# Heads-of-16 attention: late VectorE items, laying transfers of two sequences, and the last routed norm moved

### What does this kernel compute?

```python
qkv = (x @ Wqkv).reshape(b, n, 3, H, HD)          # H = HD = 16
attn = jnp.einsum('bhqd,bhkd->bhqk', q, k) * SCALE
attn = jnp.where(mask[None, None], attn, jnp.float32(-1000000000.0))   # |i - j| <= 8; none in the cross-attention
attn = jax.nn.softmax(attn, axis=-1)
out = jnp.einsum('bhqk,bhkd->bhqd', attn, v)
...
def _layernorm(x, axis=-1, eps=1e-05):
    m = jnp.mean(x, axis=axis, keepdims=True)
    v = jnp.var(x, axis=axis, keepdims=True)
    return (x - m) / jnp.sqrt(v + eps)
```

### Which lines change?

VectorE no longer walks `n_order` but an order of its own: the low part of a fill, and that of the transposed values' output ("zt"), come behind the maximum of the next quad and ahead of its copy; the addition of the residual ("na") and the last norm step ("nb") come one quad later. The fills of keys and queries move one slot back (there are two empty slots behind "x" and none behind "q"). The tiles nQs and nKm have the sequences innermost but one, so one transfer lays two sequences; keys and queries have semaphores of their own, the keys' transfers are issued first, and in the first group as soon as the keys are out. ScalarE waits for the keys' transfers before it writes the next keys, and for the queries' before the next queries. The statistics and the norm of the last routed group run on VectorE behind the low part of the first group's queries.

```diff
--- before.py
+++ after.py
@@ -168,14 +168,14 @@
     r1c = r1.again()
     wA5 = pair(r1c, "wA5", [P, 1536])
     slots6 = [pair(r1c, f"w6_{i}", [P, 2 * RAW]) for i in range(2)]
-    n_Qs = r1c.place("nQs", [P, GB, PAIRS, S], F32R)
+    n_Qs = r1c.place("nQs", [P, PAIRS, GB, S], F32R)
     n_XB = r1c.place("nXB", [P, GB, D], F32)
 
 
     n_at = r2.end // 32 * 32 - 32 * KB - 2 * GB * H * ZW * 4
     n_end = Region(nc, n_at, r2.end - n_at)
     n_V = n_end.place("nV", [P, 2, GB, H, ZW], F32)
-    n_Km = n_end.place("nKm", [P, GB, PAIRS, 2, S], F32R)
+    n_Km = n_end.place("nKm", [P, PAIRS, 2, GB, S], F32R)
     wA4 = pair(r3, "wA4", [P, 2048])
     r3a = r3.again()
     bv1 = r3a.place("bv1", [P, H * 64], F32)
@@ -1334,8 +1334,11 @@
         ffn_groups(v, steps)
         residual(NG - 1)
         following()
-        norm_stats(NG - 1)
-        norm(NG - 1)
+
+        def last_norm():
+            norm_stats(NG - 1)
+            norm(NG - 1)
+        return last_norm
 
 
 
@@ -1346,7 +1349,7 @@
     NQUADS, NSEQS = NGG * NQ, NGG * GB
     NF, NK, NQF, NV = DC + 2 * DC + GB, DC, 2 * DC, 3 * DC
     ROWS = 6 * HD
-    LAID = 12 * 16
+    LAID = 6 * 16
     N = Stage()
     m = r2.again()
     N.Qc = pair(m, "nQc", [P, DC, GT])
@@ -1365,7 +1368,8 @@
     N.V, N.Km, N.Qs, N.XB = n_V, n_Km, n_Qs, n_XB
     N.s = signals("n", "g_full g_evac xt_hi qk_hi ct_hi ct_ready ctx_loaded s_full s_max p_ready pt_full pt_ready z_full "
                        "rec_done z_ready zt_full zt_hi zt_ready o_full r_done xb_ready ln_var rstd_ready x_done")
-    N.laid = [sem(f"n_laid{b}") for b in range(GB)]
+    N.q_laid = [sem(f"n_q_laid{j}") for j in range(2)]
+    N.k_laid = [sem(f"n_k_laid{j}") for j in range(2)]
     SB = (0, 1)
     TB, ZB5, EB = (2, 7), 3, 6
 
@@ -1377,7 +1381,7 @@
         return G * NF + f + 1
 
     def n_fills(G):
-        return [("x", (G, 0)), ("x", (G, 1)), None, ("k", (G, 0)), ("k", (G, 1)), ("q", (G, 0)), ("q", (G, 1)), None,
+        return [("x", (G, 0)), ("x", (G, 1)), None, None, ("k", (G, 0)), ("k", (G, 1)), ("q", (G, 0)), ("q", (G, 1)),
                 ("v", (G, 0)), ("v", (G, 1)), ("v", (G, 2)), ("v", (G, 3))]
 
     def n_order():
@@ -1393,24 +1397,62 @@
                 order.append(n_fills(G + 1)[k])
         return order
 
+    def n_order_vector():
+
+        order = [f for f in n_fills(0) if f]
+        late = []
+        for n in range(NQUADS + 12):
+            G, k = divmod(n, NQ)
+            steps = [("s", n)] if n < NQUADS else []
+            steps += late
+            if 0 <= n - 2 < NQUADS:
+                steps.append(("t", n - 2))
+            steps += [(kind, (n - at) // 4) for kind, at in (("zn", 6), ("na", 9), ("ns", 9), ("nb", 11))
+                      if (n - at) % 4 == 0 and 0 <= (n - at) // 4 < NSEQS]
+            late = [("zt", (n - 7) // 4)] if (n - 7) % 4 == 0 and 0 <= (n - 7) // 4 < NSEQS else []
+            if G + 1 < NGG and k < 12 and n_fills(G + 1)[k]:
+                late.append(n_fills(G + 1)[k])
+            order += steps
+        return order
+
     def n_sync(sp, beside):
         s = N.s
+        def lay(to, j, own, c, x, done):
+            seqs, tok = slice(2 * j, 2 * j + 2), slice(2 * j * S, (2 * j + 2) * S)
+            sp.dma_start(to[own, :, seqs, :].rearrange("e p b s -> e p (b s)").bitcast(F32),
+                         c[:, x, tok].bitcast(F32)).then_inc(done[j], 16)
+
+        def lay_keys(j):
+            for x in range(2):
+                for t in range(3):
+                    own = slice(HD * (3 * x + t), HD * (3 * x + t + 1))
+                    lay(N.Km[:, :, x, :, :], j, own, N.Kc[t // 2], x, N.k_laid)
+
+        def lay_queries(j):
+            for x in range(2):
+                for t in range(3):
+                    own = slice(HD * (3 * x + t), HD * (3 * x + t + 1))
+                    lay(N.Qs[:, :, :, :], j, own, N.Qc[t % 2], x, N.q_laid)
+
         for G in range(NGG):
-            for b in range(GB):
-                if b == 0:
-                    sp.wait_ge(s["g_evac"], n_filled(G, NQF + 1))
+            sp.wait_ge(s["g_evac"], n_filled(G, NK + 1))
+            sp.sem_inc(waited_sp, 1)
+            if G == 0:
+                lay_keys(0)
+                lay_keys(1)
+                sp.wait_ge(s["g_evac"], n_filled(G, NQF + 1))
+                sp.sem_inc(waited_sp, 1)
+                lay_queries(0)
+                lay_queries(1)
+            else:
+                for j in range(2):
+                    sp.wait_ge(s["s_full"], (G - 1) * NQ + 8 * j + 8)
                     sp.sem_inc(waited_sp, 1)
-                if G > 0:
-                    sp.wait_ge(s["s_full"], (G - 1) * NQ + 4 * b + 4)
-                    sp.sem_inc(waited_sp, 1)
-                tok = slice(b * S, (b + 1) * S)
-                for x in range(2):
-                    for t in range(3):
-                        own = slice(HD * (3 * x + t), HD * (3 * x + t + 1))
-                        sp.dma_start(N.Qs[own, b, :, :].bitcast(F32),
-                                     N.Qc[t % 2][:, x, tok].bitcast(F32)).then_inc(N.laid[b], 16)
-                        sp.dma_start(N.Km[own, b, :, x, :].bitcast(F32),
-                                     N.Kc[t // 2][:, x, tok].bitcast(F32)).then_inc(N.laid[b], 16)
+                    lay_keys(j)
+                    if j == 0:
+                        sp.wait_ge(s["g_evac"], n_filled(G, NQF + 1))
+                        sp.sem_inc(waited_sp, 1)
+                    lay_queries(j)
             if G in beside:
                 beside[G]()
             if G >= NG - 1 and G + 2 < NGG:
@@ -1509,8 +1551,9 @@
             G, k = divmod(n, NQ)
             b, q = divmod(k, 4)
             c = n_of(G)
-            if q == 0:
-                pe.wait_ge(N.laid[b], (G + 1) * LAID)
+            if q == 0 and b % 2 == 0:
+                pe.wait_ge(N.k_laid[b // 2], (G + 1) * LAID)
+                pe.wait_ge(N.q_laid[b // 2], (G + 1) * LAID)
             if n >= 2:
                 pe.wait_ge(s["p_ready"], n - 1)
             bank = ps[:, SB[n % 2], :]
@@ -1518,8 +1561,8 @@
                 nc.tensor.matmul(bank, identb[:, :], c.mask[:, :, :].rearrange("p a b -> p (a b)"), start=True, stop=False)
             for i in range(2):
                 p = 2 * q + i
-                last = nc.tensor.matmul(bank[:, i * 2 * S:(i + 1) * 2 * S], N.Qs[0:ROWS, b, p, :],
-                                        N.Km[0:ROWS, b, p, :, :].rearrange("p x t -> p (x t)"),
+                last = nc.tensor.matmul(bank[:, i * 2 * S:(i + 1) * 2 * S], N.Qs[0:ROWS, p, b, :],
+                                        N.Km[0:ROWS, p, :, b, :],
                                         start=c.mask is None, stop=c.mask is None or i == 1)
             last.then_inc(s["s_full"], 1)
 
@@ -1602,9 +1645,9 @@
             elif kind in ("k", "q"):
                 G, ch = i
                 c = n_of(G)
-                if kind == "k" and ch == 0 and G > 0:
-                    for b in range(GB):
-                        act.wait_ge(N.laid[b], G * LAID)
+                if ch == 0 and G > 0:
+                    for j in range(2):
+                        act.wait_ge((N.k_laid if kind == "k" else N.q_laid)[j], G * LAID)
                         act.sem_inc(waited_act, 1)
                 b_col = c.bk if kind == "k" else c.bq
                 bias = {} if b_col is None else {"bias": b_col[:, ch:ch + 1]}
@@ -1627,7 +1670,7 @@
         nc.vector.tensor_tensor(N.XT[1][:, ch, :], ps[:, G0 + (G * NF + ch) % 2, :], N.XT[0][:, ch, :].bitcast(F32),
                                 ALU.subtract).then_inc(s["g_evac"], 1)
 
-    def n_vector(v, link, begun, following):
+    def n_vector(v, link, begun, beside, following):
         s = N.s
 
         def lo_qk(G, kind, ch):
@@ -1683,12 +1726,14 @@
                                     ALU.subtract, ALU.mult).then_inc(s["x_done"], 1)
 
         B_ALL = B
-        for kind, i in n_order():
+        for kind, i in n_order_vector():
             if kind == "x":
                 if i[0] > 0 or not begun:
                     n_lo_x(v, *i)
             elif kind in ("k", "q"):
                 lo_qk(i[0], kind, i[1])
+                if kind == "q" and i == (0, 1):
+                    beside()
             elif kind == "v":
                 value(*i)
             elif kind == "s":
@@ -1892,14 +1937,14 @@
                 for ch in range(DC):
                     n_lo_x(v, 0, ch)
 
-            ffn_vector(v, link, start_n)
+            last_norm = ffn_vector(v, link, start_n)
             v.sem_inc(stage_done, 1)
 
             def start_m6():
                 v.wait_ge(prep_done, U_PAIR6)
                 mix_vector_start(v, M6)
 
-            n_vector(v, link, True, start_m6)
+            n_vector(v, link, True, last_norm, start_m6)
             v.sem_inc(stage_done, 1)
             mix_vector(v, M6)
             v.sem_inc(stage_done, 1)
```

### Where does the old version spend its time?

One profiled execution on the slowest core, in us unless ns is written; L12 is line 12 of the kernel. 1 busy time (PEld: TensorE's weight loads), 2 busy tenths in 40 slices (PEclk: granted clock), 3 DMA queues, 4 the chain that ended last, 5 costly groups with the idle time before them and its releaser, 6 DMA issues.

```text
span 1829.0 us, 28974 instructions
## 1 busy us (share of the span) xinstructions
PE 1721.1 (94%) x10896; PEld 1517.8 (83%) x10896; DVE 1095.8 (60%) x2394; ACT 590.5 (32%) x1395; POOL 113.3 (6%) x105
## 2 busy tenths in 40 slices
PE   6999999988999999989999689999998999999997
PEld 5888888877989999977777578888888888989896
DVE  6767667675555455565455457777777364444446
ACT  0312222132222222212223234444554344444443
POOL 1000000000000000020000203111111000000001
PEclk9999999998999999989999889998888799999999
DMA  5000000001111111000000132222322000000001
GB/s 197 1 24 1 13 12 12 35 1 57 35 34 35 33 34 33 29 1 29 30 0 1 39 97 70 70 75 74 100 69 60 12 12 24 24 23 23 23 23 46
DMA packets 71427, 69.00 MB, mean 38 GB/s; under 512 B 7712, under 2 KB 61216, under 8 KB 71200
## 3 DMA queue, kind: packets, MB, share of 16 engines
q1 hardware_dynamic: 71328, 67.72, 12.4%
HBM read 36.24 MB, written 2.10 MB: 21 GB/s over the span
## 4 chain that ended last, share of the span: by engine, by line
PE 60%; issue 16%; DVE 13%; SPq 6%; ACT 4%; DMA 1%; POOL 0%; DVEq 0%; POOLq 0%; ACTq 0%
PE ps L111 17%; PE ps L112 16%; PE ps L113 16%; SPq L1410 3%; SPq L1412 3%; PE ps L411 3%; PE ps L430 2%; DVE negm L1696 2%; ACT nPr L1616 2%; PE ps L419 1%; PE ps L1544 1%; DVE nPT L1700 1%; PE ps L440 1%; DVE X L917 1%; PE ps L407 1%
## 5 line engine op out<-in xcount | busy, mean ns | idle before, releaser
L898 DVE TENSOR_TENSOR m6hT_l<-m6h,m6hT_h 128x512 fp32r<-128x512 f32 x128 | 88.7, 693 | 189.9 <-ACT m6hT_h L804 189.7
L1616 ACT ACTIVATE nPr<-ps,negm 128x128 f32<-128x128 f32 x512 | 145.9, 368 | 165.5 <-DVE negm L1696 165.4
L900 DVE SCALAR_TENSOR_TENSOR m2hT_l<-ps,m2hT_h 128x512 fp32r<-128x512 f32 x128 | 88.4, 691 | 157.1 <-ACT m2hT_h L806 157.1
L806 ACT ACTIVATE m2hT_h<-ps 128x512 fp32r<-128x512 f32 x128 | 76.4, 597 | 281.6 <-PE ps L113 281.6
L1544 PEld LDWEIGHTS ps<-nV,nPT 128*128 128x128 f32 x1024 | 133.7, 204 | 36.3 <-issue 22.8
L1544 PE MATMUL ps<-nV,nPT 128*128 128x17 f32 x1024 | 135.4, 266 | 28.2 <-DVE nz L1663 14.5
L803 ACT ACTIVATE m6h<-ps,m6b 128x512 f32<-128x512 f32 x128 | 88.3, 690 | 220.0 <-PE ps L113 205.3
L495 ACT ACTIVATE a1Pr<-ps,negm 128x128 f32<-128x128 f32 x256 | 73.0, 368 | 260.1 <-DVE negm L559 260.1
L111 PE MATMUL ps<-w_h,m6hT_h 128*128 128x256 f32 x512 | 145.3, 284 | 1.4 <-DVE X L917 0.8
L112 PE MATMUL ps<-w_l,m6hT_h 128*128 128x256 f32 x512 | 145.5, 284 | 0.0
L113 PE MATMUL ps<-w_h,m6hT_l 128*128 128x256 f32 x512 | 145.5, 284 | 0.0
(11 more groups left out here) (269 smaller groups left out, 4313.9 us busy)
## 6 DMA issues: line engine op xcount, KB each, us to landing
nQs<-nQc_h SPq DMA_DIRECT2D x128, 64.0 KB, 2.7
nKm<-nKc_h SPq DMA_DIRECT2D x128, 64.0 KB, 2.6
raw<-in_w_e1i SPq DMA_DIRECT2D x9, 512.0 KB, 3.5
raw<-in_w_e1o SPq DMA_DIRECT2D x9, 512.0 KB, 3.5
raw<-in_w_e6i SPq DMA_DIRECT2D x9, 512.0 KB, 3.5
raw<-in_w_e6o SPq DMA_DIRECT2D x9, 512.0 KB, 3.5
raw<-in_w_a SPq DMA_DIRECT2D x8, 512.0 KB, 4.2
nQs<-nQc_l SPq DMA_DIRECT2D x64, 64.0 KB, 2.7
```

The lines of the kernel that those rows point to most:

```text
L806: nc.scalar.activation(c.hT[0][:, ch, :], ps[:, u % 2, :], ACT.Relu).then_inc(c.s["hi_ready"], 1)
L898: last = nc.vector.tensor_tensor(c.hT[1][:, ch, :], c.h32[:, u % 2, :], c.hT[0][:, ch, :].bitcast(F32), ALU.subtract)
L900: last = nc.vector.scalar_tensor_tensor(c.hT[1][:, ch, :], ps[:, u % 2, :], 0.0, c.hT[0][:, ch, :].bitcast(F32), ALU.max, ALU.subtract)
L1616: last = nc.scalar.activation(N.Pr[:, i % 4, j, :], ps[:, SB[i % 2], j * S:(j + 1) * S], ACT.Exp, bias=negm[:, i % 4, j:j + 1])
```

### How fast was the old version?

| | before |
|---|---|
| time, median of 3 | 1872.77 us (1837.56 to 1873.42) |
| the profiled execution | 1831.05 us, span 1829.0 us |
| PE / PEld busy | 1721.1 us (94%) / 1517.8 us (83%) |
| DVE / ACT / POOL busy | 1095.8 (60%) / 590.5 (32%) / 113.3 us (6%) |
| mean granted TensorE clock | 0.954 of full speed |

### What was predicted before the run?

TensorE runs nearly back to back, so outside the start only its waits and reduced clock can be won. 15 + 8 + 12 = 35 us, giving 1838 off the median, 1803 off the lowest; predicted 1824 us, 8 in 10 between 1788 and 1850.

### What happened to the run time?

Change in run time: +0.89%.

| | before | after |
|---|---|---|
| median of 34 executions | 1859.27 us | 1859.27 us |
| lowest and highest | 1829.58 to 1879.67 us | 1840.72 to 1876.53 us |
| ratio to before, with 95% interval | | 1.0089 (1.0063 to 1.0115) |
| the profiled execution | 1831.05 us | 1866.96 us, span 1864.8 us |

Ratios here compare only the executions within 1.5% of the fastest of their kernel, so this one can stand above 1 while the medians are equal: the change took the short executions away (under 1850 us were 12 of 34 before and 5 of 34 after). The forecast gain of 35 us did not come. The two profiled executions lie at opposite ends of their kernels' times, the one before near the shortest, the changed one near the longest, so what differs between them is larger than what differs between the kernels.

The account below looks back on a forecast made before the run.

Parts of the forecast that it names:

- The forecast gain of 35 us: Whole kernel: the sum of 15 us at the start, 8 us of waits in later groups and 12 us of clock.
- The start of the run: Laying of the first group: half the transfers, keys' begun near 1028.5, first scores near 1041; 15 us won.
- Moving the last routed norm: VectorE before the first laying: norm no longer ahead of the keys, so their transfers start about 2 us sooner, near 1028.5.
- Later groups, 8 us from fewer waits: Groups after the start: no wait of the keys' eviction at borders, maximum not held by the low part; 8 us.
- The clock, forecast as a gain of 12 us: TensorE's granted clock, 0.78 in the start and 0.85 in a later group: fuller work should keep it higher; 12 us.
- The price of the late items: VectorE's late items: no cost in the sum; slower only if over 0.1 us per each of 128 quads; near 1885, 0.05.
- The way to no gain that the prediction held strongest: Clock falls elsewhere equally, late low parts delay probabilities' copy; start's 15 us, less some, remain; about 1860; within 2% 0.45.
- The spread of the times: Times of the kernel before: three measured times lie 36 us apart, as much as the forecast sum.

### Why was the prediction wrong?

The main cause of the measured outcome: one of the late items, the addition of the residual, was moved into the quad in which VectorE also does the norm's statistics. With that addition alone put back by one quad the kernel took 1816.07 us, 1.6% less than the kernel before (ratio 0.984), where the change as made has a ratio of 1.009. With the addition alone late, and the other items of the sequence's end in their old places, it was 1.002. Most of this goes by way of TensorE's clock, as the next table shows.

Every execution has its span and its mean granted clock on record. For each kernel the pairs lie on a straight line, to within 1 to 3 us, that falls by 14 to 17 us for each hundredth of clock. So kernels can be compared at the same clock. They ran on different chips, but on each of three the kernel before gives 1852 to 1853 us at a clock of 0.94.

| kernel | executions | mean clock | mean span | span at clock 0.94, by the line |
|---|---|---|---|---|
| before (three chips) | 75 | 0.942 | 1848.7 us | 1852 us |
| changed | 36 | 0.930 | 1855.8 us | 1839 us |
| changed, VectorE on the old order | 12 | 0.940 | 1841.6 us | 1842 us |
| changed, old layout and transfers | 12 | 0.933 | 1854.4 us | 1845 us |
| changed, only the fills' low parts late | 12 | 0.950 | 1818.7 us | 1834 us |
| changed, residual addition put back | 7 | 0.950 | 1816.9 us | 1833 us |
| changed, only fills and addition late | 12 | 0.939 | 1844.0 us | 1842 us |

At equal clock the changed kernel is 13 us shorter than the kernel before. It then runs at a lower clock, and at 15 us for each hundredth that takes the gain away. (For the kernel before on the chip of the main comparison no clocks are on record. Its mean time there, 1856 us, fits a clock of 0.939 on the same line; against that the changed kernel's clock costs some 14 us.) Putting the addition back wins 6 us at equal clock, and about 32 us by the clock.

How the addition acts is seen in VectorE's rows of the changed kernel in its second group:

```profile
1120.67 0.69 DVE L1741 TENSOR_REDUCE negm<-ps 128x4 f32<-128x512 f32 x1 [1.06 <-PE ps L1564]
1121.27 0.41 DVE L1696 COPY nV<-ps 128x256 f32<-128x256 f32 x1
1121.61 0.68 DVE L1745 COPY nPT<-ps 128x512 f32<-128x512 f32 x1
1122.20 0.41 DVE L1713 TENSOR_TENSOR nr<-ps,nXB 128x256 f32<-128x256 f32 x1
1122.65 0.43 DVE L1718 BATCH_NORM_STATS2 stats<-nr 128x6 f32<-128x256 f32 x1
...
1123.52 0.68 DVE L1741 TENSOR_REDUCE negm<-ps 128x4 f32<-128x512 f32 x1
...
1125.33 0.42 DVE L1706 TENSOR_TENSOR nz<-ps,nrec 128x256 f32<-128x256 f32 x1
```

The addition (nr) stands between the copy of the probabilities and the statistics; from the copy's start to the next maximum's it is 1.91 us, and the normalised values (nz) start 4.66 us behind the first maximum. With the items of the sequence's end at their old quads, and only the fills' low parts late, the same stretch reads:

```profile
1117.86 0.69 DVE L1741 TENSOR_REDUCE negm<-ps 128x4 f32<-128x512 f32 x1 [0.76 <-PE ps L1564]
1118.47 0.41 DVE L1696 COPY nV<-ps 128x256 f32<-128x256 f32 x1
1118.80 0.68 DVE L1745 COPY nPT<-ps 128x512 f32<-128x512 f32 x1
1119.40 0.42 DVE L1718 BATCH_NORM_STATS2 stats<-nr 128x6 f32<-128x256 f32 x1
...
1120.38 0.69 DVE L1741 TENSOR_REDUCE negm<-ps 128x4 f32<-128x512 f32 x1
...
1122.19 0.42 DVE L1706 TENSOR_TENSOR nz<-ps,nrec 128x256 f32<-128x256 f32 x1
```

1.58 and 4.33 us: with the late addition the normalised values come a third of a microsecond later. It is so throughout: over the sequences at full clock the median from the first maximum to the normalised values is 4.66 us in each kernel with the late addition, 4.2 and 4.3 in the two with the fills late and the addition in its old quad, and 4.05 in the kernel before. TensorE needs the normalised values before it may overwrite their bank with the next sequence's products. How late shows best where the clock is mostly held, in the last group with the unneeded wide matmul added to the cross-attention of both kernels. The changed kernel:

```profile
1380.15 1.04 PE L1589 MATMUL ps<-nV,nPT 128*128 128x17 f32 x8 [0.71 <-DVE nz L1708]
```

and the kernel before:

```profile
1391.05 1.04 PE L1546 MATMUL ps<-nV,nPT 128*128 128x17 f32 x8 [0.25 <-issue]
```

0.71 us of idleness, ended by the normalised values, for 0.25 that no other engine ended. At full clock the fourth quad of a sequence took 2.9 us in the self-attention groups of the changed kernel and 2.5 in the kernel before. Not all of this is the addition's, since with it put back that quad still took 2.7 us, and the first quad is shorter by some 0.2 us in the changed kernel. So the direct cost of the addition's place is the 6 us of the table, or the 9 us between its two kernels with only the fills late, without and with the late addition. The rest came by way of the clock. TensorE's rows of the changed kernel, at the end of the seventh group:

```profile
1367.08 0.96 PE L1587 MATMUL ps<-nV,nPT 128*128 128x17 f32 x8
...
1368.58 0.60 PE L1574 MATMUL ps<-ident,nPr 128*128 128x128 f32 x4
1370.10 1.64 PE L1587 MATMUL ps<-nV,nPT 128*128 128x17 f32 x8 [0.92 <-DVE nz L1706]
```

TensorE waits 0.92 us for the normalised values, and from there on everything takes its half-clock time: eight products 1.64 us for 0.96. All ten falls of the clock between 1095 and 1380 us came within 3 us behind such a wait, of 0.7 to 1.8 us. Two of them lasted long, 34 and 92 us; windows inside them:

```profile
1370.40:1462.40 92.00, 87.95 (x406) 86.05 (x406) 49.42 (x106) 29.96 (x96) 6.15 (x8) 0.50 0.21 32
1271.50:1305.40 33.90, 33.90 (x159) 33.61 (x159) 18.71 (x40) 12.96 (x42) 2.92 (x4) 0.50 0.52 86
```

A quad of scores, transposes and products takes 1.6 us at full clock and 3.0 at half. The kernel before has ten falls too in its like stretch, none longer than 10.2 us, 51 us together; in the changed kernel they last 191 us together. So in these two executions it is not the number of the falls but their length that differs. Long falls are not the late addition's alone: one execution with VectorE on the old order had one of 75 us, and the slowest with the addition put back one of 72. By the mean clocks of the table they are rarer there. That the clock carries the loss is also shown by adding work: with an unneeded matmul of 512 columns in each quad of the cross-attention the changed kernel took 1836.48 us at the median instead of 1859.27 (ratio to the kernel before on the same chip 0.999 instead of 1.009), its last four groups 180.1 us instead of 207.0, with 48 us of half clock instead of 141.

That two items stacked in one quad do the harm, and not the addition's lateness by itself, is argued from the rows above and not shown: no run moved the statistics one quad later along with the addition.

Point by point:

- The start of the run, forecast at 15 us as the surest term. The mechanism was right, the size wrong. The first group fell from 56.0 to 40.3 us, but the first scores came at 1049.2 us, not at 1041, since the large transfers need 3.4 to 10.8 us to land where 2.5 were assumed; the eviction of the next keys followed at 1060.0 and not at 1052. What was left is 9.9 us at the start of the second group (1.0 of them from the stages ahead), and with VectorE on its old order the first group was 46.4 us: part of this is the late items' and not the laying's.
- Moving the last routed norm was to give about 2 us. With the old transfers and the moved norm the queries were ready for laying at 1027.3 us instead of 1033.1 in the profiled executions, of which 3.5 us lie already in the stages ahead; some 2 us are right there. In the changed kernel itself the keys' transfers began at 1028.2 us, not at the forecast 1026.5.
- Later groups, 8 us from fewer waits. With the fills alone late the self-attention groups behind the first took 128.2 us against 136.9 before; their clock was 0.99 against 0.96, so about half of this is clock. At equal clock the late fills are worth some 9 us in the whole kernel (1842 to 1834 us in the table), so the mechanism and its size are right. The late addition spends 6 to 9 us of them again.
- The clock, forecast as a gain of 12 us on the grounds that fuller work keeps it higher. This step failed, and with its sign: the mean granted clock is 0.930 instead of 0.939 to 0.942, a loss of 14 to 19 us. TensorE was busy for 51.20 of 51.20 us in the last group and had half clock throughout. Half clock followed a wait of under 1 us, and then held although no wait followed in that group. The Trainium skill, "TensorE: Matmul & The Clock Gate", section "A second HAM failure mode: psum-queue depth-cycling", tells of a kernel whose TensorE idles briefly between groups of matmuls, often enough that its clock changes back and forth between the levels; the ten falls behind waits of 0.7 to 1.8 us agree, the 92 us spent at half clock behind one of them do not look like it. Its section "Part 1: The HAM clock gate" says that activity releases the throttle; a group that is busy at every moment and stays at half clock does not bear that out for these small matmuls, as this profile counts busy.
- The price of the late items, put at nothing in the sum. The prediction named them in its rivals, but only as a delay of the probabilities' copy, and for a slower kernel as over 0.1 us for each quad. It never asked which quads of VectorE were already the full ones; the statistics' quad was. What they delayed was the normalised values.
- The way to no gain that the prediction held strongest, the clock falling elsewhere by as much as is won, is the nearest to what happened. Its time, about 1860 us, is met by luck: it was counted from a median of 1872.77 us of three executions, with most of the start's 15 us kept; over 34 executions the kernel before has 1859.27 us, and nothing of the start is left in the time.
- The spread of the times was taken for noise of the measurement. It is the clock, largely that of the cross-attention: the kernel before spread over 49 us in 35 executions on one chip, and with the unneeded wide matmul, on the same chip, over 13 us in ten; and span and mean clock lie on one line to within 2 to 3 us.

What stays open: why a fall of the clock lasts 3 to 10 us in one order and 34 or 92 us in another (read from one profiled execution of each), and why the clock of the same program falls in some executions and not in others. What the laying is worth is known in part: at equal clock the laying with the shifted fill slots and the moved norm wins 10 us (1852 to 1842), and the new layout and transfers alone, with the late items, 6 us (1845 to 1839). In the measured times little of it shows: with VectorE on its old order, laying and norm changed, the ratio was 0.9985 (0.9942 to 1.0027), and with the wide matmul added to both, 0.9943 against 0.9958.

### What carries over to other kernels?

When a loop's items are put one step later on an in-order engine, add up what each step then holds: an item that lands in the step that is already the longest delays all behind it, though the sum of the work is unchanged. Where TensorE's work is many small matmuls, a sub-microsecond wait is to be priced at what half clock costs behind it, and "busier" is no argument that the clock will hold. If a kernel's times spread by some per cent on one core, look at the granted clock stage by stage before taking the spread for noise, and compare two kernels at the same mean clock as well as by their times: it tells what the change saved and what the clock took.

### What did the runs show of the hardware?

- Merging two transfers of 64 KB (pieces of 512 bytes) into one of 128 KB (pieces of 1 KB) doubled the DMA engines' time for the same bytes: over the 32 us from 1033 to 1065 the kernel before moved 97 GB/s at a share of 0.38, the changed one 126 GB/s at 1.06 from 1028 to 1050. On the whole page the hardware queue's share rose from 12.4% to 18.3% for 67.7 MB in both, though the packets fell from 71328 to 43680. In the first laying a piece of 512 bytes kept a DMA engine for 27 ns and one of 1 KB for 133 ns (medians). Every transfer here goes from 128 partitions to 16. The Trainium skill, "DMA: Bandwidth & Descriptors", section "Bandwidth", says of transfers from HBM that those under 64 KB are dominated by their descriptors, and advises batching; here, between tiles in SBUF, the larger transfer was the slower one per byte, and what in its shape does it was not tried.
- A useless matmul made a kernel faster: 0.2 us of work in each of 64 quads, and the median of the changed kernel fell by 23 us. The two medians are from different chips: in the ratios to the kernel before on the same chip it is 1.0% (0.9991 and 1.0089), and by the medians of all executions 0.6%.
- A wait of TensorE of 0.92 us was followed by 92 us at half clock, the first 66.9 us of them without any idle time (1370.4 to 1437.3).
